# Second experts: first layer as one fp32 matmul per row tile in place of three fp32r matmuls on high and low parts

### What is the reference?

```python
flat = hidden.reshape(T, d)                       # 2048 x 128
router_logits = flat @ router_w + router_b
...
sh = _gelu_exact(flat @ sw1 + sb1)                # 128 -> 256
shared_out = (sh @ sw2 + sb2) / N_SHARED
h1 = _gelu_exact(einsum('td,edh->teh', flat, rw1) + rb1[None])   # 8 experts, 128 -> 256 each
expert_out = einsum('teh,ehd->ted', h1, rw2) + rb2[None]
mixed = einsum('ted,te->td', expert_out, weights) # weights: top 2 of 8, the others zero
return shared_out + mixed
```

### What does the change do?

The high and low parts of the weights and of the input are no longer made (one ScalarE and one VectorE instruction for the weights, four of each for the input), and `w1s` and `h4s` are gone. Each tile is one fp32 matmul of the weights as loaded and the turned input, waiting on the semaphore of the turned input.

```diff
-        h4s = stack1[:, :, :, :].rearrange("p g w t -> p (g w t)").rearrange("p (i x t) -> p i x t", i=2, x=2)
-        w1s = sb("w1s", [128, 2, NF1 * 128], F32R)
...
# ScalarE
-            def high1(q):
-
-                nc.scalar.activation(h4s[:, q % 2, 0, :], h2t[:, 2 * T * q:2 * T * (q + 1)],
-                                     ACT.Copy).then_inc(f_xh, 1)
-
             def before_last1():
                 act.wait_ge(c_ev, 16 * B)
-                high1(0)
-                high1(1)
                 for f in range(NF1):
                     gelu1(0, f)
...
-            def w1_high():
-                act.wait_ge(s_zx, B)
-                nc.scalar.activation(w1s[:, 0, :], wl("w1b"), ACT.Copy).then_inc(f_w1h, 1)
-
-            run_loop(act, body1, past=2, first=w1_high, started=True, last=before_last1)
+            run_loop(act, body1, past=2, started=True, last=before_last1)
...
-            high1(2)
-            high1(3)
# VectorE
-            def low1(q):
-                dve.wait_ge(f_xh, q + 1)
-                nc.vector.tensor_tensor(h4s[:, q % 2, 1, :], h2t[:, 2 * T * q:2 * T * (q + 1)],
-                                        h4s[:, q % 2, 0, :].bitcast(F32), ALU.subtract).then_inc(f_xl, 1)
-
-            def before_last1():
-                low1(0)
-                low1(1)
-
-            def w1_low():
-                dve.wait_ge(f_w1h, 1)
-                nc.vector.tensor_tensor(w1s[:, 1, :], wl("w1b"), w1s[:, 0, :].bitcast(F32),
-                                        ALU.subtract).then_inc(f_w1l, 1)
-
-            run_loop(dve, body1, past=2, aside=w1_low, started=True, last=before_last1)
+            run_loop(dve, body1, past=2, started=True)
...
-            low1(2)
-            low1(3)
# TensorE, hidden1
                 if f == 0:
-                    pe.wait_ge(f_xl, q + 1)
-                cols = slice(f * 128, (f + 1) * 128)
-                for wp, xp in ((0, 0), (0, 1), (1, 0)):
-                    ins = mm(ps_b[n % 2][:, :], w1s[:, wp, cols], h4s[:, q % 2, xp, :],
-                             start=(wp + xp == 0), stop=(wp == 1))
-                ins.then_inc(f_h, 1)
+                    pe.wait_ge(c_h4, 2 * q + 2)
+                mm(ps_b[n % 2][:, :], wl("w1b", f * 128, 128), h2t[:, 2 * T * q:2 * T * (q + 1)], start=True,
+                   stop=True).then_inc(f_h, 1)
...
-                pe.wait_ge(f_w1l, 1)
```

More of the change, by code:

```diff
@@ L288, in build @@
         acc = sb("acc", [128, 2, 2, C])
-        h4s = stack1[:, :, :, :].rearrange("p g w t -> p (g w t)").rearrange("p (i x t) -> p i x t", i=2, x=2)
-        w1s = sb("w1s", [128, 2, NF1 * 128], F32R)
-        f_w1h, f_w1l = sem("w1_high"), sem("w1_low")
-        f_xh, f_xl = sem("input_high"), sem("input_low")
         f_lg, f_r, f_exp = sem("logits1"), sem("routing1_vector"), sem("routing1_exp")
```

### What did one profiled run look like?

The page is one execution under the profiler, slowest core; times in us unless marked ns, Lnnn a source line. Parts: engine busy times, 40 slices in busy tenths (PEclk is TensorE's granted clock), DMA queues, the critical chain, the costliest instruction groups (busy, mean ns, idle before and its releaser), DMA issues.

```text
span 754.8 us, 14945 instructions
## 1 busy us (share of the span) xinstructions
PE 652.4 (86%) x5124; PEld 411.4 (55%) x5124; DVE 522.1 (69%) x1255; ACT 468.6 (62%) x979; POOL 310.4 (41%) x471
## 2 busy tenths in 40 slices
PE   5877988988888889877598998999899799999996
PEld 3333444444444334376465655565565465888886
DVE  3367699999999814756478889888888403555346
ACT  1016688888888875301287988898899767224320
POOL 2215244455354232037575777787778300000000
PEclk9759799999999998989688999999999898999999
DMA  7306232132123000000210210210220000000000
GB/s 312 87 2 197 65 92 69 36 81 70 47 69 81 15 2 1 1 0 1 56 40 19 57 39 19 56 46 19 52 55 3 1 0 1 8 8 8 15 8 15
DMA packets 18509, 33.08 MB, mean 44 GB/s; under 512 B 4522, under 2 KB 10835, under 8 KB 18052
## 3 DMA queue, kind: packets, MB, share of 16 engines
q1 hardware_dynamic: 17604, 28.97, 14.2%
q0 software_dynamic: 832, 3.17, 1.2%
HBM read 8.95 MB, written 1.07 MB: 13 GB/s over the span
## 4 chain that ended last, share of the span: by engine, by line
PE 48%; DVE 21%; ACT 12%; issue 10%; POOL 5%; DMA 2%; SPq 0%; DVEq 0%; POOLq 0%; ACTq 0%
PE bank L1622 9%; DVE negmax L936 8%; PE bank L1567 7%; PE bank L1302 5%; PE bank L1494 4%; ACT prob L778 4%; PE bank L1323 4%; PE bank L1349 3%; PE bank L1505 3%; PE bank L1484 2%; ACT hid L835 2%; DVE negmax L1122 2%; DVE clip L1115 2%; PE bank L1405 2%; PE bank L1273 2%
## 5 line engine op out<-in xcount | busy, mean ns | idle before, releaser
L936 DVE TENSOR_REDUCE negmax<-bank 128x2 f32<-128x512 f32 x256 | 164.1, 684 | 40.0 <-PE bank L1302 39.6
L660 ACT ACTIVATE probs<-bank 128x512 f32<-128x512 f32 x256 | 139.0, 596 | 40.8 <-PE bank L1309 38.4
L615 POOL TENSOR_TENSOR dec<-clip,w_late 128x512 f32<-128x512 f32 x128 | 139.2, 1094 | 49.0 <-DVE clip L1115 40.4
L778 ACT ACTIVATE prob<-dec,negmax 128x256 f32<-128x256 f32 x256 | 116.6, 510 | 16.5 <-DVE negmax L1122 15.4
L1115 DVE TENSOR_SCALAR clip<-bank 128x512 f32<-128x512 f32 x128 | 87.1, 680 | 30.8 <-PE bank L1484 28.9
L1494 PE MATMUL bank<-w_early,prob 128*128 128x128 f32 x512 | 86.9, 294 | 14.7 <-ACT prob L778 14.2
L835 ACT ACTIVATE hid<-bank,w_late 128x512 f32<-128x512 f32 x72 | 49.4, 687 | 67.3 <-PE bank L1567 67.1
L1323 PE MATMUL bank<-probs,v 128*32 128x256 f32 x1024 | 83.6, 399 | 3.5 <-ACT ot L666 3.5
L1302 PEld LDWEIGHTS bank<-stack 32*128 32x128 f32 x512 | 41.8, 194 | 81.8 <-DVE negmax L936 53.9
L1122 DVE TENSOR_REDUCE negmax<-dec 128x2 f32<-128x512 f32 x128 | 86.3, 675 | 0.0
L1302 PE MATMUL bank<-stack 32*128 32x256 f32 x512 | 68.2, 342 | 20.6 <-DVE negmax L936 15.8
(11 more groups left out here) (227 smaller groups left out, 927.5 us busy)
## 6 DMA issues: line engine op xcount, KB each, us to landing
stack<-hl SPq DMA_DIRECT2D x96, 128.0 KB
stack<-hl SPq DMA_DIRECT2D x128, 64.0 KB, 2.1
w_late<-in_late SPq DMA_DIRECT2D x1, 3379.0 KB, 14.6
tabs<-table_rows POOLq DMA_DIRECT2D x1, 2048.0 KB, 12.7
w_early<-in_early SPq DMA_DIRECT2D x1, 1160.0 KB, 5.3
x_all<-in_x SPq DMA_DIRECT2D x1, 1024.0 KB, 7.3
tabs<-table_rows POOLq DMA_DIRECT2D x1, 1024.0 KB, 15.2
out<-x_all SPq DMA_DIRECT2D x8, 128.0 KB, 2.0
```

The source lines that it names most:

```text
L615: gp.tensor_tensor(dec[:, u % 4, :], clip[:, u % 2, :], wl("decay"), ALU.mult).then_inc(c_mul, 1)
L660: nc.scalar.activation(probs[:, r % 2, j, :], ps_t[n % 3][:, :], ACT.Exp, scale=SCALE0).then_inc(s_exp, 1)
L778: ins = nc.scalar.activation(prob1[:, h % 2, t * T:(t + 1) * T], dec[:, h % 4, t * T:(t + 1) * T], ACT.Exp, bias=negmax1[:, h % 4, t:t + 1])
L936: nc.vector.tensor_reduce(negmax[:, g, w, :, j], ps_s[n % 3][:, :].rearrange("p (t k) -> p t k", t=NT), AX.X, ALU.max, negate=True).then_i ...
```

### How long did it take before?

| what | value |
| --- | --- |
| median of 3 runs | 756.01 us |
| profiled execution, its time | 756.49 us |
| its span | 754.8 us |
| busy PE, DVE, ACT, POOL | 652.4, 522.1, 468.6, 310.4 us |
| mean granted TensorE clock | 0.935 |
| L1567 PE, `hidden1`, three matmuls a tile | 216 records, 64.8 us |
| L835 ACT, `gelu1` | 72 records, 49.4 us, 687 ns each |
| granted clock 601 to 605 us, 607 to 619 us | 0.50, 1.00 |
| granted clock 623 to 629 us, 631 to 662 us | 0.50, 1.00 |
| first two gelus of `gelu1` start | 603.02 and 604.30 us |
| first maximum of the second attention (L1122) | 373.99 to 374.67 us |
| ACT table load for its first exponential (L778) | 374.40 us, 1.28 us long |
| first exponential starts | 375.69 us |

### What was predicted before the run?

It took TensorE and ScalarE alternating over two banks to pace the last phase: +6.9 us there, -3.4 (perhaps -4.5) in the second attention, net about +3, so 758.9 us, range 754.0 to 762.5.

### Faster or slower?

The kernel needs nearly the same time, 0.47% more.

The change makes the kernel slower: 759.58 us (median of 22 runs, 755.20 to 763.57) against 756.15 us (22 runs, 753.77 to 758.06), a ratio of 1.0047 with a 95% interval of 1.0031 to 1.0063. The profiled execution took 758.22 us, its span is 756.6 us.

What follows compares the result with a forecast made beforehand.

Steps and rivals of the forecast that it cites:

- groups: Second experts, 36 tiles between second layers in groups of four: the chain's stall adds about +0.35 us a group, +3.1 us.
- chains and clock: Second experts: some 26 unbroken tiles at full clock +2.1 us; tiles at clock 0.50, 1.28 to 1.7 us each, +1.7 us.
- attention: Second attention without the two preparations of the split weights: gives back -3.4 us, perhaps -4.5.
- key step: Last phase's two-bank loop: fp32 tile priced from the first experts' first layer, 0.955 us against 0.87, plus 0.08 us a tile.
- if the clock held: Second attention: gives back perhaps -4.5 us if TensorE's clock no longer falls just after the pause for the weights' low part.
- VectorE's 3.08 us for the low part: Second attention, between two heads: ScalarE idles 2.46 us for its maximum; removal gives about -2.4 us.
- ScalarE's 2.12 us for the high part: Second attention's start: it delays the table load and first exponential; removal gives about -1.0 us.
- strongest way to the faster side: Last phase: fp32 weights arrive in time, loop stays 0.86 to 0.87 us, attention's gain remains, clock kept: about 753 us.
- The eight short ones for the input: Input's high and low parts leave ScalarE and VectorE, where neither sets the pace: 0 us.

### Why was the prediction right, and which terms were off?

The prediction was 758.9 us with slower as the likeliest outcome, and 759.58 us was measured. It had the tiles of the second experts cost 6.9 us more and the second attention give 3.4 us back once the weights' high and low parts are no longer made there. These two effects are the two that the runs show: +6.53 and -3.83 us in the profiled executions. That the total came so close is in part luck: the terms were off by +1.1 us (groups), -1.4 us (chains and clock) and -0.4 us (attention), which nearly cancel, and the sum of the terms was +3.5 us, of which the forecast took +2.9.

**Main cause: the fp32 tile holds TensorE longer, and the loop over two banks hides only a part of that.** With the tiles spread between other matmuls so that none waits, a tile of 128 x 512 holds TensorE for 0.858 us as one fp32 matmul and for 0.695 us as three fp32r matmuls. With fp32 tiles and the weight preparations still made, the kernel took 763.4 us (ratio 1.011, interval 1.0086 to 1.0134), and its second experts 161.8 us against 155.2. The Trainium skill, page "FP8 and Floating Point Precision", section "TensorE Precision Notes", lists true fp32 as four passes through the array, one for each product of high and low parts; by that rule the split form saved the low-by-low product, and the runs agree, since a fourth fp32r matmul a tile brought nearly the fp32 rhythm (0.99 us a tile against 0.95) and 764.1 us. The Trainium skill, page "TensorE: Matmul & The Clock Gate", section "Back-to-back issue gap", gives N/2.4 + 2.5 ns as the gap of an isolated matmul at full clock, 216 ns for 512 columns. An estimate from it is 0.863 us for four, which the 0.858 us agrees with, and 0.647 us for three, where 0.695 us was measured and decides.

**The prediction's key step was to price the new tile in its loop, not by its number of matmuls.** It took 0.955 us from the first experts, which already had this form with the same gelu and the same two banks. After the change the unbroken chain ran at 0.95 us. The loss per tile is smaller than the 0.163 us that TensorE is held longer: 0.08 us in the chain and 0.116 us in the groups.

The reason can be summed from the measured times. A bank is in turn filled by its tile, read by its gelu and handed back, and the two banks take turns, so two tiles take one tile, one gelu and the two hand-overs. From the fp32r chain, 2 x 0.87 - 0.695 - 0.687 us leaves 0.36 us for the hand-overs. With the same 0.36 an fp32 tile gives (0.858 + 0.687 + 0.36) / 2 = 0.95 us a tile, and a tile of four fp32r matmuls (4 x 0.232 us = 0.93) gives 0.99; both periods were measured. The sum holds while the tile alone is shorter than the period it gives. So a longer tile passes half of its extra time on, even though 0.87 us from tile to tile for 0.695 us of work left 0.17 us of waiting, more than the 0.163 that was added: TensorE still waits in the fp32 chain, 0.95 us for 0.858 of work. Spreading the tiles took these waits away: it gave the fp32r form 4.6 us and the fp32 form 2.9. The length of the gelu was not varied, so its share in this sum is not tested apart.

**Groups of four between the second layers: +3.1 us predicted, +4.17 us measured.** The step was an estimate of 0.35 us a group, about four times the chain's 0.08; a group with its second layer went from 7.77 to 8.25 us, 0.48 more. A group starts with both banks free. Its third tile waits for the first gelu, its fourth follows at once, and the second tile is hidden behind that gelu. So three of the four tiles pass their extra time on whole, 3 x 0.163 = 0.49 us, where the chain passes on half.

**The two chains at full and half clock: +2.1 and +1.7 us predicted, +2.36 us together measured.** These are the first 36 tiles, 18 for each of the first two of the four quarters of the input, at full granted clock (+2.1) and while it was 0.50 (+1.7). Here a term was too large. Quarter 0 cost +2.14 us (from the last copy of o in the attention to the last gelu's start, 19.06 to 21.20). Quarter 1 cost only +0.60 (first weight load to the last gelu's start, 18.30 to 18.90), and the four small matmuls just ahead of it took 0.61 us where they had taken 1.02: the stretch at the lower granted clock was shorter than before and began later. The view of windows, TensorE alone (stretch, its length, busy and count, granted clock, DMA share, GB/s), of the kernel before:

```profile
622.00:623.00 1.00, 0.53 (x5) 0.94 0.00 0
623.00:624.00 1.00, 0.82 (x4) 0.50 0.00 0
...
627.00:628.00 1.00, 0.75 (x2) 0.50 0.00 0
...
629.00:630.00 1.00, 1.00 (x4) 0.65 0.00 0
```

And of the kernel after:

```profile
620.00:621.00 1.00, 0.41 (x4) 1.00 0.00 0
621.00:622.00 1.00, 1.00 (x4) 0.77 0.00 0
...
624.00:625.00 1.00, 1.00 (x2) 0.53 0.00 0
625.00:626.00 1.00, 1.00 (x4) 1.00 0.00 0
```

TensorE paused for 0.66 us in both. Before the change the clock fell within that pause (it ended at 623.18 us), after the change about a microsecond behind its end (620.59 us). The clock was at 1.2 GHz for some 7 us before the change and 3.5 us after it. Before the change TensorE also paused while still at the low clock (0.75 us busy in the microsecond from 627 us). What decides the length was not tested. The prediction held the length of the slow stretch fixed and repriced only the tiles in it.

**The attention without the preparations: -3.4 us predicted (-4.5 if the clock held), -3.83 us measured.** With the weight preparations out of the attention and the tiles left as three fp32r matmuls (that kernel leaves out the low part of the weights) it took 751.3 us (ratio 0.994, interval 0.9918 to 0.9962), with the attention at 233.75 us against 237.32. With the two preparations put back into the changed kernel it was 237.30. VectorE's 3.08 us for the low part was worth about what was said, -2.4 predicted. It stood between two heads, and ScalarE's exponential behind it waited. Counted from ScalarE's last copy of v ahead of the attention, the exponential before that pause came 0.45 us earlier after the change (34.64 in place of 35.09 us) and the one behind it 3.04 us (35.91 in place of 38.95), so the pause itself was worth 2.6. ScalarE's 2.12 us for the high part, ahead of the table load and the first exponential, was overrated at -1.0. The first exponential came 1.2 us earlier, but the next one only 0.2 us, as the timeline of the kernel after shows:

```profile
373.59 0.91 ACT L774 ACTIVATE prob<-dec,negmax 128x256 f32<-128x256 f32 x2 [10.54 <-DVE negmax L1105]
376.51 0.91 ACT L774 ACTIVATE prob<-dec,negmax 128x256 f32<-128x256 f32 x2 [2.01 <-DVE negmax L1105]
```

It then waited 2.01 us for VectorE's next maximum, where it had waited 1.02 us: the early engine met the next wait. The remaining 0.8 us came later in the attention. There the clock had fallen to 1.2 GHz from 405 to 411 us, after the pause on VectorE, and it stayed at full speed in that stretch after the change; it fell at 430 us instead. How much of the 0.8 us is the clock's was not separated.

**The prediction's strongest way to the faster side did not come.** It had the fp32 loop stay at 0.86 to 0.87 us a tile, with only the attention's gain left; the chain was at 0.95.

### What carries over to other kernels?

Before changing the form of a matmul inside a loop of two banks, measure three numbers: how long a tile holds TensorE when it waits for nothing, how long the activation takes, and the period of the loop. Here two tiles took one tile, one activation and 0.36 us of hand-overs, so TensorE waited in both forms, and a longer tile still cost: half of its extra 0.163 us in the unbroken chain, three quarters in a group of four. The waiting that is left on TensorE is no cushion for a longer tile; spreading the tiles among other matmuls is what took it away. Dropping a high and low split pays in the engines that made the parts only if they stood in someone's way: a 3 us instruction between two heads of a tight pipeline was worth 2.6 us. The eight short ones for the input were priced at nothing, and no run took them out alone.

### What did the runs show that was not expected?

- Three fp32r matmuls of 512 columns cost 0.232 us each at the full granted clock (0.695 us a tile), an fp32 matmul 0.858 us, a quarter of which is 0.2145 us. Why the fp32r one takes 8% more than that quarter was not tested.
- Removing ScalarE's copy of the input before the first gelu moved a wait onto the activation table load. The timeline of the kernel before has the load start ahead of the first tile, and the gelu follow the tile's end:

```profile
601.02 1.28 ACT L835 ACT_TABLE_LOAD   x1
...
603.02 0.69 ACT L835 ACTIVATE hid<-bank,w_late 128x512 f32<-128x512 f32 x1 [0.71 <-PE bank L1567]
```

  In the kernel after, the load itself waits for the first tile:

```profile
598.37 1.28 ACT L831 ACT_TABLE_LOAD   x1 [3.13 <-PE bank L1532]
...
599.67 1.27 ACT L831 ACTIVATE hid<-bank,w_late 128x512 f32<-128x512 f32 x2
...
600.41 6.09 PE L1532 MATMUL bank<-h2t,w_late 128*128 128x512 f32 x12 [0.41 <-ACT hid L831]
```

  In the program two waits now stand in a row ahead of the gelu, where the input's copy used to come between them; the timeline shows that the load waits for the tile, and no run tested why. The first gelu came some 1.3 us later than its tile allowed, and TensorE stood for 0.41 us. In the first experts of both kernels the first load waits for TensorE too (0.83 us), and there as well two waits stand ahead of the gelu. The Trainium skill, page "ScalarE: Activation LUTs", section "What ACT_TABLE_LOAD costs", measures the load at 1283 ns, and the 1.28 us here agree. The drain of some 1380 ns that it counts on top was not seen here: the gelu started 0.02 us behind the load.
- The kernel after scatters more than the kernel before: 755.2 to 763.6 us against 753.8 to 758.1 over 22 runs each, the longest with a mean granted clock of 0.930, the shortest with 0.949. The spread was not traced further.
